# The relation layer of a graph network: three slots, its own buffers for VectorE's products, maxima a batch ahead of the sums

**Profile.** The page is one execution under the profiler, slowest core; times in us unless marked ns, Lnnn a source line. Parts: engine busy times, 40 slices in busy tenths (PEclk is TensorE's granted clock), DMA queues, the critical chain, the costliest instruction groups (busy, mean ns, idle before and its releaser), DMA issues. The chain is left out here.

```text
span 5207.4 us, 50889 instructions
## 1 busy us (share of the span) xinstructions
PE 2944.2 (57%) x14002; PEld 2134.0 (41%) x14002; DVE 2335.5 (45%) x3607; ACT 1334.4 (26%) x4070; POOL 3453.4 (66%) x3633
## 2 busy tenths in 40 slices
PE   0325665546666466564366664666651666666656
PEld 0124444334544345442244442555551333343434
DVE  3447774455554433332132325444444444545454
ACT  0102221112221211111112111455531333434343
POOL 4777777477777677777377774777767655555551
PEclk9757676666676566665556566888875777787878
DMA  3234446544446333345133353333364322332343
GB/s 100 50 89 133 132 135 120 134 133 135 133 135 122 91 68 70 68 67 112 37 69 70 69 66 102 106 105 105 105 79 112 88 86 86 84 87 84 87 81 77
DMA packets 420112, 496.00 MB, mean 95 GB/s; under 512 B 116541, under 2 KB 326555, under 8 KB 419701
## 3 DMA queue, kind: packets, MB, share of 16 engines
q0 software_dynamic: 139968, 328.83, 28.6%
q1 hardware_dynamic: 279858, 163.88, 10.5%
HBM read 392.89 MB, written 99.48 MB: 95 GB/s over the span
## 5 line engine op out<-in xcount | busy, mean ns | idle before, releaser
L758 POOL DMA_INDIRECT R<-table,IDX x2460 | 2335.0, 949 | 1136.9 <-issue 739.5
L1142 PE MATMUL bank<-R,OH 128*128 128x136 f32 (+2 forms) x4920 | 1413.5, 442 | 478.7 <-issue 314.5
L1142 PEld LDWEIGHTS bank<-R,OH 128*128 128x128 f32 x4920 | 974.8, 282 | 691.1 <-issue 474.4
L874 ACT ACTIVATE OS<-bank 128x136 f32<-128x136 f32 (+2 forms) x615 | 199.5, 324 | 2370.2 <-PE bank L1155 1267.1
L1115 PE MATMUL bank<-ident,RMB 128*128 128x128 f32 x615 | 151.1, 392 | 809.9 <-DVE RMB L1700 809.9
L798 POOL DMA_INDIRECT R<-table_q,QDST x488 | 465.1, 953 | 208.0 <-issue 146.9
L1115 PEld LDWEIGHTS bank<-ident,RMB 128*128 128x128 f32 x615 | 99.4, 197 | 829.9 <-DVE RMB L1700 828.8
L1709 DVE TENSOR_TENSOR_SCAN bank<-RST,FL,bank 8x512 f32<-8x512 f32 (+2 forms) x150 | 189.4, 1262 | 541.6 <-PE bank L1115 541.6
L1665 DVE TENSOR_TENSOR SCR<-bank,R 128x16 f32<-128x16 f32 (+1 forms) x62 | 11.5, 185 | 779.6 <-DMA R<-table,IDX 642.0
L1674 DVE TENSOR_TENSOR R<-bank,R 128x2048 f32<-128x2048 f32 (+1 forms) x93 | 211.4, 2274 | 312.3 <-DMA R<-table,IDX 311.0
L779 POOL DMA_INDIRECT R<-in_L_gnn_rel_emb,T4S x240 | 236.5, 985 | 102.8 <-issue 72.5
(11 more groups left out here) (263 smaller groups left out, 4506.3 us busy)
## 6 DMA issues: line engine op xcount, KB each, us to landing
R<-table,IDX POOLq DMA_INDIRECT x2460
outd<-OS SPq DMA_DIRECT2D x123, 193.5 KB
R<-rel_rows SPq DMA_DIRECT2D x70, 256.0 KB, 3.8
outd<-OS SPq DMA_DIRECT2D x246, 68.0 KB
outd<-OS SPq DMA_DIRECT2D x246, 64.5 KB
QW<-qtable SPq DMA_DIRECT2D x246, 64.0 KB
rel_rows<-R SPq DMA_DIRECT2D x10, 1536.0 KB, 6.3
QW<-table SPq DMA_DIRECT2D x123, 64.0 KB
```

What stands on the lines that cost most here:

```text
L758: nc.gpsimd.indirect_dma_start(out=kv[:, t - b * BT, s, 0:width], out_offset=None, in_=table[l][:, :], in_offset=bass.IndirectOffsetOnAxis ...
L1142: last = nc.tensor.matmul(ps_o[t % 2][:, 0:w], OH[:, g % 5, i, :], wv[:, i * W + s, :, :].rearrange("p h c -> p (h c)"), start=(s == 0), s ...
```

**Old kernel.**

| what | us |
|---|---|
| median of 3 runs (5214.45 to 5231.59) | 5225.33 |
| profiled execution | 5209.15 |
| its span | 5207.4 |
| GpSimd busy | 3453.4 (66%) |
| TensorE matmuls busy | 2944.2 (57%) |
| VectorE busy | 2335.5 (45%) |
| ScalarE busy | 1334.4 (26%) |
| SyncE issuing the key loads, 2425.9 on | 119.4 |

**Task.**

```python
x = x + L0(h)   # two transformer convolutions, 8 heads: softmax over the edges of a destination
x = x + L1(h)   # two GAT layers, 1 head, self loops added
x = x + L2(h)   # attention summed by the source of an edge
x = x + L3(h)   # relation layer:
    v, u, r = h[dst], h[src], rel_emb[rel_id]
    for msg, w in ((r, w_edge), (u, w_node), (u + r, w_comp)):
        a = softmax over the edges of dst of sum(msg * v)
        out += tanh(segment_sum(a * msg) @ w)        # then + h
```

**Modification.** The relation layer gets the order of the other four: PE, ScalarE and VectorE treat the sums of batch b - 1 behind the row maxima of batch b. It has three slots for gathered rows, as the others have. ScalarE's two weighted products go to one buffer (KGA), made, awaited and freed tile by tile; VectorE's two (u and r times the third weight) go to two alternating buffers each (KGU, KGR) that lie in memory of SK, of the weights and biases of the first block and in a new buffer, and TensorE adds both in matmuls of their own, so that a tile has 12 matmul calls for its slots where it had 8. The products of the scores lie in the memory Z, shared with the sort buffers and the padded keys, hence one wait of VectorE at the layer's start. 18 tiles of relations are gathered in each of the five gaps, 14 before. The 122 key loads are issued four per batch within the fourth layer. Not shown: the semaphores and counts for three slots, places of the divisor columns, buffer offsets.

```diff
@@ -48,8 +48,8 @@
-PER_GAP, GAPS = 14, 5
-PARTS = (range(0, 6), range(6, 12), range(12, 14))
+PER_GAP, GAPS = 18, 5
+PARTS = (range(0, 6), range(6, 12), range(12, 18))
 AHEAD = [t for t in range(NT) if t * PER_GAP * GAPS // NT != (t + 1) * PER_GAP * GAPS // NT]
@@ -120,8 +120,9 @@
         NW = sb("NW", [P, NTL, 8])
-        W4 = [sb(f"W4_{n}", [D, 4 * D]) for n in range(2)]
-        B4 = [sb(f"B4_{n}", [P, 4 * D]) for n in range(2)]
+        WB = sb("WB", [P, 16 * D])
+        W4 = [WB[:, 4 * D * n:4 * D * (n + 1)] for n in range(2)]
+        B4 = [WB[:, 4 * D * n:4 * D * (n + 1)] for n in range(2, 4)]
         WG = [sb(f"WG_{n}", [D, D + 2]) for n in range(2)]
@@ -144,7 +145,9 @@
-        SX = [sb(f"SX{k}", [P, NSORT]) for k in range(2)]
+        Z = sb("Z", [P, 2 * NSORT + 3 * (EC + W - 1)])
+        SX = [Z[:, k * NSORT:(k + 1) * NSORT] for k in range(2)]
+        RWA = sb("RWA", [P, BT * W * D])
         SIGN = sb("SIGN", [P, PHASES - LANES + 1])
@@ -183,20 +186,28 @@
         def ring(l):
-            return 2 if ROWS[l][0] == "kg" else 3
+            return 3
 ...
         def prods(l):
-            return part(8192 if ROWS[l][0] == "kg" else 12288, [BT, W, D])
-
-        RWT = part(10240, [BT * W, D])
+            if ROWS[l][0] == "kg":
+                return Z[:, 0:BT * W * D].rearrange("p (t s d) -> p t s d", t=BT, s=W)
+            return part(12288, [BT, W, D])
         def weighted(l, b):
-            kind, h, c = ROWS[l][:3]
-            first = 12288 if kind == "kg" else 14336 + (b % 2) * 2176
-            return part(first, [BT * W, h, c + 1])
+            h, c = ROWS[l][1:3]
+            return part(14336 + (b % 2) * 2176, [BT * W, h, c + 1])
+
+
+        KGA = part(12288, [BT * W, 259])
+
+        def flat(t):
+            return t.rearrange("p (n d) -> p n d", d=D)
+
+        KGU = [part(16432, [BT * W, D]), flat(SK[:].rearrange("p t d -> p (t d)")[:, 0:BT * W * D])]
+        KGR = [flat(RWA[:]), flat(WB[:])]
@@ -572,23 +585,24 @@
                 sp.wait_ge(s_rel[k], 16 * W * n * (gap + 1))
-                src = (K3F[:, 0:512 * n].bitcast(f32) if k == 2 else
-                       part(3400 + 512 * members[0], [512 * n])).rearrange("p (i c) -> p i c", i=n)
-                sp.dma_start(rel_rows[first * P:(first + n) * P, :].rearrange("(i p) c -> p i c", p=P), src
-                             ).then_inc(s_relw[k], 16)
+                srcs = ([(0, 4, RWA[:]), (4, 2, Z[:, 2 * NSORT:2 * NSORT + 1024])] if k == 2 else
+                        [(0, n, part(3400 + 512 * members[0], [512 * n]))])
+                for i, m, src in srcs:
+                    sp.dma_start(rel_rows[(first + i) * P:(first + i + m) * P, :].rearrange("(i p) c -> p i c", p=P),
+                                 src.rearrange("p (i c) -> p i c", i=m)).then_inc(s_relw[k], 16)
 ...
                     sp.wait_ge(S["wt"], nth(4, b - ring(4)))
-                    sp.wait_ge(S["wta"], b - ring(4) + 1)
+                    sp.wait_ge(S["wta"], tiles_of(b - ring(4))[-1] + 1)
                 for t in tiles_of(b):
 ...
                         for m in range(3):
-                            sp.wait_ge(s_relw[m], 16 * (i // PER_GAP + 1))
+                            sp.wait_ge(s_relw[m], (16, 16, 32)[m] * (i // PER_GAP + 1))
                         sp.dma_start(edges(4, b)[:, t - b * BT, :, D:2 * D],
                                      rel_rows[i * P:(i + 1) * P, :].rearrange("p (s c) -> p s c", s=W)
-                                     ).then_inc(s_relin[b % 2], 16)
+                                     ).then_inc(s_relin[b % 3], 16)
@@ -604,18 +618,20 @@
                     relations_out(4, 2)
-                    for b in range(2):
+                    for b in range(3):
                         relation_rows(b)
 ...
                         sp.dma_start(sorted_keys.rearrange("(p c) -> p c", p=P), SX[in_order][:]).then_inc(s_sortedw, 16)
-                    if l == 4 and 1 <= b < NB - 1:
-                        relation_rows(b + 1)
                     if b >= 1 and b + 2 < NB:
 ...
                         row_starts(l, b + 1)
+                    if l == 3:
+                        keys_of_batches(b)
+                    if l == 4 and 1 <= b < NB - 2:
+                        relation_rows(b + 2)
                     if b >= 1:
@@ -626,10 +642,11 @@
-            def keys_of_batches():
-                sp.wait_ge(s_off, 1)
-                sp.wait_ge(s_sortedw, 16)
-                for n in range(QB):
+            def keys_of_batches(b):
+                if b == 0:
+                    sp.wait_ge(s_off, 1)
+                    sp.wait_ge(s_sortedw, 16)
+                for n in range(4 * b, min(4 * b + 4, QB)):
                     sp.load([regs[0]], OFFI[0:1, n:n + 1])
@@ -642,8 +659,6 @@
                     relations_out(p - 1, 1)
-                if p == 3:
-                    keys_of_batches()
                 row_layer(p, p)
@@ -772,7 +787,7 @@
                     if gap and k == 2:
-                        pool.wait_ge(s_relw[k], 16 * gap)
+                        pool.wait_ge(s_relw[k], 32 * gap)
                     for i in members:
@@ -889,18 +904,18 @@
-            def rows_weighted(l, b):
-                wv, e = weighted(l, b), ET[:].rearrange("p t s h -> p (t s) h")
-                n = len(tiles_of(b)) * W
+            def rows_weighted(l, b, t):
+                e = ET[:].rearrange("p t s h -> p (t s) h")
                 kv = edges(l, b).rearrange("p t s c -> p (t s) c")
+                first = (t - b * BT) * W
                 act.wait_ge(S["ex"], nth(l, b))
                 if b >= 1:
-                    act.wait_ge(S["o"], nth_tile(l, tiles_of(b - 1)[-1]))
-                nc.scalar.activation(wv[:, 0:n, :, D], e[:, 0:n, :], ACT.Copy)
-                for i in range(n):
-                    for h, first in ((0, D), (1, 0)):
-                        last = nc.scalar.activation(wv[:, i, h, 0:D], kv[:, i, first:first + D], ACT.Copy,
-                                                    scale=e[:, i, h:h + 1])
+                    act.wait_ge(S["o"], nth_tile(l, t - BT))
+                nc.scalar.activation(KGA[:, first:first + W, 0::129], e[:, first:first + W, :], ACT.Copy)
+                for i in range(first, first + W):
+                    for col, c in ((1, D), (130, 0)):
+                        last = nc.scalar.activation(KGA[:, i, col:col + D], kv[:, i, c:c + D], ACT.Copy,
+                                                    scale=e[:, i, col // 130:col // 130 + 1])
                 last.then_inc(S["wta"], 1)
@@ -914,25 +929,25 @@
                         row_onehots(l, b + 3)
+                    before_ = tiles_of(b - 1) if b else range(0)
+                    for t in before_[0:2]:
+                        taken_out(l, t)
+                    exponentials(l, b)
                     if kg:
-                        exponentials(l, b)
-                        rows_weighted(l, b)
                         for t in tiles_of(b):
-                            taken_out(l, t)
+                            rows_weighted(l, b, t)
+                            for u in before_[2:4]:
+                                if u - t == 2 - BT:
+                                    taken_out(l, u)
                     else:
-                        before_ = tiles_of(b - 1) if b else range(0)
-                        for t in before_[0:2]:
-                            taken_out(l, t)
-                        exponentials(l, b)
                         for t in before_[2:4]:
 ...
                             nc.scalar.activation(SX[1 - turn_from[n]][:], ps_rt[:], ACT.Copy).then_inc(s_turned, 1)
-                if not kg:
-                    for t in tiles_of(NB - 1):
-                        taken_out(l, t)
+                for t in tiles_of(NB - 1):
+                    taken_out(l, t)
@@ -1131,21 +1146,27 @@
                     g = l * NB + b
-                    wv = weighted(l, b)
                     if i == 0:
                         pe.wait_ge(S["wt"], nth(l, b))
-                        if kind == "kg":
-                            pe.wait_ge(S["wta"], b + 1)
+                    if kind == "kg":
+                        pe.wait_ge(S["wta"], t + 1)
                     if n > 2:
 ...
                     for s in range(W):
-                        last = nc.tensor.matmul(ps_o[t % 2][:, 0:w], OH[:, g % 5, i, :],
-                                                wv[:, i * W + s, :, :].rearrange("p h c -> p (h c)"),
-                                                start=(s == 0), stop=(s == W - 1))
+                        first, end = s == 0, s == W - 1
                         if kind == "kg":
-                            last = nc.tensor.matmul(ps_o[t % 2][:, 258:258 + D], OH[:, g % 5, i, :],
-                                                    RWT[:, i * W + s, :], start=False, stop=(s == W - 1),
+                            nc.tensor.matmul(ps_o[t % 2][:, 0:259], OH[:, g % 5, i, :], KGA[:, i * W + s, :],
```

(85 more changed lines are left out.)

**Forecast.** The relation layer's loop through VectorE's maxima, the transposition and two tiles of sums was to bound its interval at 27.3 us, GpSimd close behind. Sum: 5225 - 300 - 53 + 15 + 12, about 4900 us, range 4845 to 4965.

**Outcome.** Faster: a run takes 7.7% less time than it did.

The kernel after took 4824.5 us (median of 4 runs, 4822.81 to 4825.76), the kernel before 5225.36 us beside it: a ratio of 0.9235, 95% interval 0.9219 to 0.9251. That is 401 us less where about 325 were forecast, and it lies 20 us under the range.

A forecast was written before the change was run, and what follows sets the result against it.

The forecast's parts named there:

- nothing was kept busy: Relation layer: no engine kept busy; 24 batches took 900 us, 37.5 us each, while TensorE, VectorE and ScalarE take turns.
- VectorE's wait behind the sums: Relation layer: VectorE idles 18.74 us until TensorE finishes the previous batch's sums; running sums behind the next maxima removes this.
- The interval: Relation layer, per batch: 26.5 us if the clock stays up, 30 if it falls after each idle; taken as 27.3.
- The loop: Relation layer: 16.2 us of VectorE from maxima back to next row maxima, 0.8 us transposition, two of four tiles of sums.
- a third matmul: TensorE's sums, relation layer: three matmuls for two add, by estimate, 0.3 us a tile.
- A fall: TensorE's clock, relation layer: falling after each idle would make the interval 30 us instead of 26.5.
- the old interval: Relation layer of the kernel before: 37.5 us a batch, from 24 batches in 900 us.
- A batch more in the pipeline gives back 15 us: Relation layer: one more batch in the pipeline costs 15 us against the roughly 300 us saved.
- The key loads: Ahead of the fourth layer: loaded per batch, GpSimd's 72.9 us wait for VectorE goes; with added gathers, 53 us saved.
- The gaps: Between layers: 16 more gathers, 20 us, enter each gap; two gaps hide them in the table wait, one in another wait.
- the one before the relation layer pays about 12 us: Gap before the relation layer: the added gathers cost about 12 us there.
- The way it could have ended slower: TensorE at half clock throughout, with 16 more matmuls a batch: 23 us becomes some 40, 5275 us in all; slower 0.02.

**Why the direction was right and the time too high.**

The main cause of the gain is the relation layer's interval, the time from one batch to the next, which fell from 36.88 to 25.99 us, 327 of the 385.5 us between the two profiles. TensorE's sums of a batch now run while VectorE works toward the next batch's row maxima, so that VectorE no longer idles 18.7 us a batch behind them. With the old order alone put back the interval is 31.35 us, so 5.4 us of it are shown to be the order's.

The other 5.5 us depend on what else is in place. With the old order and, besides, TensorE made to wait until ScalarE has weighed all four tiles of a batch and not the first alone, the interval is 36.84 us, and TensorE's idle time ahead of the sums is 10.5 us where it was 5.1. So under the old order the hand-over by tiles is worth 5.5 us. Under the new order TensorE finds nothing to wait for: ScalarE's last product of a batch is done before TensorE's first sum of it, at 4323.54 and 4324.74 us in the round shown and by 1.19 us or more in all rounds whose first sum begins between 4013 and 4715 us. By this reading the order with a hand-over by batch would have reached nearly the same interval. That kernel was not run, so how the 10.9 us divide between order and hand-over is no fixed split.

The third slot is a condition, not a gain of its own: three slots with the old order and the hand-over by batch give 36.84 us, no better than before, but the new order with two slots gives 31.78. So are the 18 tiles ahead: with 14 GpSimd needs 28.2 us a batch and the interval is 28.62.

Point by point:

- That nothing was kept busy, and that VectorE's wait behind the sums would go, was right: its idle time ahead of the scan fell from 445.7 us in 24 batches to 8.3 in 26. The whole gain was given to the order. With the old order put back alone only half of it was lost, because the hand-over by tiles, which the prediction did not name, holds the other half under the old order; whether the new order needs it was not tested, and the trace shows no wait for it.
- The interval was forecast as 27.3 us, from 26.5 with the clock up and some 30 in a round in which it falls; it came out at 25.99. The loop was right: VectorE's leg from the return of the maxima to the next row maxima, then the transposition, then two tiles of sums. Its terms were too large, and this is the step that failed by most. A round at the full clock took 24.9 us and not 26.5: VectorE's leg 15.5 us for 16.2, because the product for the carried row, 0.5 us, now comes behind the row maxima and the maxima return at the full clock; the two tiles of sums 8.7 us for 9.4; the transposition 0.7 us for 0.8.
- The sums were too large because a third matmul was to cost 0.3 us a tile, an estimate with no row behind it, and cost none at the full clock: the matmuls of a tile's four slots begin 0.88 to 0.89 us apart (4305.18, 4306.07, 4306.95), as before (4519.31, 4520.19). The columns are 515 in both. The Trainium skill's "TensorE: Matmul & The Clock Gate", section "Back-to-back issue gap", puts the spacing in a stream down to weight load and matmul together, overlapped; at these sizes in fp32 the trace shows the added loads hidden.
- The clock did fall, after a wait of 3.24 us, in 16 of 27 rounds. A fall cost 1.7 us (26.6 for 24.9) where 3.5 had been taken. On average that is 1.0 us a round, and the forecast had put in 0.8: a fall at half the price and more often, so this term came out near by luck. In the stretches looked at the clock was granted at 0.95 (0.77 before), with 3.2 us of idle a batch where it had been 10.2 and 2.7. The section "HAM oscillation — how this bites in real kernels" of the Trainium skill's page "TensorE: Matmul & The Clock Gate" describes a loop in which TensorE waits in each round and starts each round at the lower clock; the kernel before shows that, the kernel after only in part of its rounds. The granted clock rises kernel by kernel as the waits go: 0.77 before, 0.86 with the old order and the hand-over by tiles, 0.95 after.
- Over thirty intervals the 1.3 us too much are 39 us. 19 of them were given back by the old interval, taken as 37.5 us from rounds in full course while the mean over the layer is 36.88 (the first two are 30.7 and 29.2 us); rounding 306 to 300 us adds 6. That leaves the 27 us by which the layer's gain, 327 us, exceeded the 300.
- "A batch more in the pipeline gives back 15 us" was wrong, and the second step that failed: the stretch from the last products to the end shrank from 101.2 to 91.4 us, a miss of 25 us. In both kernels the sums of about two batches are still to be done when the last products begin; the new order only overlaps them better, and the last matmul of the sums begins 42.1 us after the last products where it began 51.8 us after them.
- The key loads were right in mechanism and size: GpSimd's wait of 72.9 us for VectorE before the fourth layer went and the added gathers took 20, forecast 53, measured 53.2; with the loads alone put back in one block the layer ends 52.0 us later.
- The gaps: "the one before the relation layer pays about 12 us" was 7 us too small. The stretch from the last GAT product to the first relation product grew by 18.9 us, and with 14 tiles a gap it was 873.5 us, as before (872.9), so the added gathers make it.
- The first two layers, which were to stay as they were, ended 14.6 us earlier. It is the size of rel_rows: with 14 tiles a gap the GAT layers began at 1766.0 us, and at 1753.1 with the same 14 tiles and the tensor only declared as large as 18 need. That the later tensors' places in DRAM are behind it is the likely reading; which address matters stays open.
- The sum by profiles: -326 forecast, -385.5 measured, of which 27 us are the interval, 25 the end and 15 the first layers, less 7 in the gaps. The 15 us that are missing from there to the 401 are no mechanism: the profiled run of before lay 16 us under its median, and the forecast was taken from the median.
- The way it could have ended slower, TensorE at half clock throughout, did not come: the granted clock rose to 0.95. It is the shorter waits that go with it and not the added matmuls: with the same twelve matmuls a tile but a wait of 10.5 us a batch it was 0.80.

**What to carry to other kernels.**

Where engines take turns, list each wait of the loop with its grain: under the old order a hand-over by tile instead of by batch was worth 5.5 us of 36.8. Under the new order nothing waited for it. What one part of a change is worth depends on which others are in place, so parts that are taken away one after the other give a split that holds for that sequence alone. A third slot or fewer gathers show nothing while another wait closes the loop, and cost 5.8 and 2.6 us an interval when missing once it is gone, so an experiment on a buffer has to be made on the kernel after. Before giving a pipeline a drain cost, count what is left at the end in the old kernel as well.

**What the runs showed of the hardware that was not expected.**

A larger DRAM tensor that is never filled moved a stage: 20 more tiles of room in rel_rows brought the first GAT product from 1766.0 to 1753.1 us, with VectorE's waits for gathers of 11.7 and 13.6 us near the end of the first layer falling to 8.4 and 7.0.

Splitting a 387-column and a 128-column fp32 matmul into 259, 128 and 128 columns cost nothing at the full clock: 0.88 to 0.89 us for a slot either way.

The same wait of TensorE, 3.24 us, was followed by a fall of its clock in some rounds and not in others of one layer: 24.91 us at a granted clock of 1.00, then 26.57 us at 0.94.
